# Cross and ragged attention take split queries and keys from SBUF: masked key copies in place of a DRAM round trip

## The chip, the cores and the metric
One Trainium2 chip, all 8 cores, each with 4 of the 32 batches (data parallel, no exchange). The metric is the device time of the slowest core in microseconds.

## The reference
For each batch x is 128 tokens by 256 features. Three layers with attention, one without, then experts:

```
x += tanh(g0) * cross(LN(x), ctx)      # 16 heads of 16, keys and values from ctx (128 tokens)
x += tanh(g1) * ragged(LN(x))          # 8 heads of 32; token slice e uses only the first 256 / 2**e features
x += tanh(g2) * LN(x) * decayed_sum(ctx*ctx)
x += tanh(g3) * relative(LN(x))        # 16 heads of 16, softmax((q k + q pos[shifted]) / 4) v, then
                                       # top-4 of 32 experts: relu(x2 @ keys[e]) @ values[e] * gate[e]
```

All three attentions compute, for each head h, `softmax(q_h k_h^T) v_h` over 128 queries and 128 keys. Queries and keys are needed more exactly than one fp16 number holds, so they are used as a pair high + low.

## The kernel before, in words
Features lie on partitions for the projections: `queries_keys` (L687, products in L684) leaves K and Q transposed in PSUM bank 3, feature by token, two tiles of 128 features. `high_parts` (L888, ACT, L901 or L897) writes fp16 high parts into `qk_parts`, `low_parts` (L1075, DVE, L1085 or L1080) the fp16 remainders. A head is 16 (or 32) of the 128 partitions, and the kernel wants all operands of a head on one partition set: `store_parts` (L533, three DMAs, L539 and L542) writes the parts to `qk_scratch` in DRAM four times over, and `load_stack` (L544, L550) reads them back so that in `qk_stack` 64 (cross, relative) or 128 partitions (ragged) hold the four combinations of high and low of one head. `scores` (L737, L748) then needs one product of 128 columns per head, four for a unit of four heads into one PSUM bank. There are three slots of `qk_stack` (`STACKS`), two of `qk_parts` and of `qk_scratch`.

Work is cut into 12 steps, cross of batches 0 to 3, then ragged, then relative (n = 0 to 11), with 4, 2 and 4 units. A unit goes through scores, `maxima` (DVE, L1093), `exps` (ACT, L920), `transposes` (PE, L758), `copy_pT` (DVE L1099 or ACT L927) and `values` (PE, L769); a step ends with `inverses`, `norm_heads`, `output` (L784) and `update` (L1120, L1123, L1125). Norms alternate DVE (L1006, L1008, L1016, L1040, L1046) and POOL (`rstd`, L604, L606). A relative step also multiplies its stacked queries with the positions (`rel_products`, L734), copies them (ACT, L912), and sends them through `rel_scratch` (stored at L555, loaded with a shift of one per row at L565) before its scores can add them (L746).

The experts' weights come in 16 chunks through four staging buffers (`stage_weights`, L530, L531); POOL multiplies each by a power of two (L627), ACT writes the high part (L952), POOL the low part (L634). `hidden` (L818, L831) and `outputs` (L836, L852) run over the chunks twice, first for batches 0 and 1, once both of their relative steps are done, then for 2 and 3.

The order on each engine is fixed at build time by `timetable` (L155): every stage has an engine, a duration, inputs and, for DMAs, a transfer time; a list scheduler takes, among the stages that could start within `PATIENCE` of each other, the one with the longest remaining way (plus `HASTE` per step, L125, and less 60,000 for stages of the weights). Engines then run these lists in order and wait on semaphores. The stages `fetch` (weights of the later layers, `FETCHES`, L137) and `stage` share SP's queue with `store` and `load`. `scale_wq` (POOL, L647, L651) scales the query weights of the ragged and relative layer once they have landed.

Of the kernel before, what the change touches and what calls it, by code (L numbers as in the profile page):

```python
# [20 lines left out]
ALU = mybir.AluOpType  # L21
# [15 lines left out]
STACKS = 3  # L37
CHUNK = 2
# [116 lines left out]
def timetable():  # L155
# [33 lines left out]
    for n in range(STEPS):  # L189
# [31 lines left out]
        for u in range(units(n)):  # L221
# [12 lines left out]
            add("pe", "scores", n, u, 1080 if rel else 240, [("load", n, 0), ("rel_load", n, u)] + ([("exp", *unit(user))] if user >= 0 else []))  # L234
# [120 lines left out]

def norm_index(i, n):

    return sum(kind(j) >= min(i, RELATIVE) for j in range(n + 1))
# [25 lines left out]
def build(nc, a, out):  # L384
    with ExitStack() as ctx:
# [40 lines left out]
        parts, stack = sb("qk_parts", [P, 2, 2, 2, KT * S], F16), sb("qk_stack", [P, STACKS, 2, GROUPS, KT, S], F16)  # L426
# [51 lines left out]
        qk_done, qk_hi, qk_split, parts_stored, stack_loaded = sem("qk_done"), sem("qk_hi"), sem("qk_split"), sems("parts_stored", 2), sems("stack_loaded", STACKS)  # L478
        v_done, v_copied = sem("v_done"), sem("v_copied")
# [18 lines left out]
        with nc.Block() as block:  # L498
            @block.sync
            def _(sp):  # L500
# [32 lines left out]
                def store_parts(n):  # L533

                    if n >= 2:
                        sp.wait_ge(stack_loaded[(n - 2) % STACKS], 16 * ((n - 2) // STACKS + 1))
                    sp.wait_ge(qk_split, n + 1)
                    q, k = qk_scratch[n % 2][0], qk_scratch[n % 2][1]
                    sp.dma_start(k.rearrange("p (i j) w -> p i (j w)", i=2),  # L539
                                 parts[:, n % 2, 1].rearrange("p j w -> p (j w)").unsqueeze(1).to_broadcast([P, 2, 2 * KT * S])).then_inc(parts_stored[n % 2], 16)  # L540
                    for j in range(2):
                        sp.dma_start(q[:, j:TERMS:2], parts[:, n % 2, 0]).then_inc(parts_stored[n % 2], 16)  # L542

                def load_stack(n):  # L544

                    if n >= STACKS:
                        sp.wait_ge(scores_done, unit_index(n - STACKS + 1, 0))
                    sp.wait_ge(parts_stored[n % 2], 48 * (n // 2 + 1))
                    src = bass.AP(qk_scratch[n % 2], 0, [[D, P], [32 * TERMS * D, 2 * GROUPS], [1, D]])
                    sp.dma_start(stack[:, n % STACKS].rearrange("p q u k s -> p (q u) (k s)"), src).then_inc(stack_loaded[n % STACKS], 16)  # L550
# [108 lines left out]
            def _(pe):  # L659
# [61 lines left out]
                def half(n, p):  # L721

                    return slice(0, P) if kind(n) == RAGGED else slice(p * (P // 2), (p + 1) * (P // 2))

                def rel_products(n, h):
# [4 lines left out]
                    if h == 0:  # L730
                        pe.wait_ge(stack_loaded[n % STACKS], 16 * (n // STACKS + 1))
                    wait(pe, rel_copied, j)
                    for i, (r, t, p, head) in enumerate(members(n, h // 2)[2 * (h % 2):2 * (h % 2) + 2]):
                        ins = nc.tensor.matmul(bF[:, i * RELP:(i + 1) * RELP], stack[half(n, p), n % STACKS, 0, r, t, :], pos[half(n, p), r, t, :], start=True, stop=True)  # L734
# [503 lines left out]
```

## Time and profile before
| | us |
|---|---|
| median of three runs (lowest, highest) | 302.76 (298.95, 303.38) |
| span of the profiled execution, slowest core | 300.6 |
| spans of the eight cores | 289.5 to 300.6 |
| busy: PE, DVE, ACT, POOL | 242.0, 205.3, 150.9, 107.2 |

The profile is of one execution, on its slowest core (core 5). Its span runs from the first to the last instruction; the times of the runs also hold what lies around that, and the trace gives no other time of its own for that execution. Busy time is the time in which an engine had at least one instruction under way.

### The profile page before, as it was taken

To read this page: it belongs to the slowest core of one execution; us is meant where nothing else is said; L and a number is where in the kernel's file an instruction comes from. 1 tells how busy PE (TensorE), PEld (TensorE's weight loads), DVE (VectorE), ACT (ScalarE), POOL (GpSimd) and SP (SyncE) were. 2 spreads that over 40 slices of the span, in tenths; PEclk is the share of its full clock that TensorE was granted. 3 is DMA by queue.
4 is the path that set the end of the run, shared out by engine and by line. 5 is a ranking of instruction groups with operands and counts; after the bars stand their busy time and mean duration, and the time that the engine had idled before them with its cause. 6 is when DMAs were issued, how large, how long until landed. Compare 5 with 4: busy or idle time off the path is not lost.

```text
span 300.6 us, 5867 instructions; the slowest of 8 cores (289.5 to 300.6 us)
## 1 busy us (share of the span) xinstructions
PE 242.0 (81%) x1880; PEld 176.9 (59%) x1880; DVE 205.3 (68%) x548; ACT 150.9 (50%) x543; POOL 107.2 (36%) x155
## 2 busy tenths in 40 slices
PE   0456794997764668749978997999999999999994
PEld 0445562766553547316434546577766779788883
DVE  1343685897879784943732484767677899988886
ACT  2033993888965556535954675543464333221220
POOL 3143127786795776783755142000000020000000
PEclk9979999899999897966975895999999999999999
DMA  5888899522889655899995366242331000100001
GB/s 96 228 244 257 245 222 271 161 72 77 198 274 262 168 145 159 237 258 226 261 273 128 105 175 176 75 137 70 105 108 37 2 0 3 35 2 0 2 3 35
DMA packets 57629, 41.58 MB, mean 138 GB/s; under 512 B 2944, under 2 KB 56448, under 8 KB 57472
## 3 DMA queue, kind: packets, MB, share of 16 engines
q1 hardware_dynamic: 57168, 41.13, 49.9%
q8 instruction: 16, 0.26, 0.4%
q14 instruction: 13, 0.11, 0.2%
q10 hardware_dynamic: 432, 0.08, 0.1%
HBM read 25.47 MB, written 15.73 MB: 137 GB/s over the span
## 4 chain that ended last, share of the span: by engine, by line
PE 51%; DMA 21%; DVE 14%; issue 5%; SPq 3%; ACT 3%; POOL 1%; DVEq 0%; ACTq 0%
PE bank L831 13%; PE bank L852 11%; PE bank L684 7%; DMA rel_shifted<-rel_scratch 5%; PE bank L746 5%; DMA qk_stack<-qk_scratch 5%; PE bank L758 4%; DMA rel_scratch<-rel_rows 4%; DMA ctxT<-in_ctxT 3%; DMA relative_weights<-in_relative_weights 3%; PE bank L748 3%; DVE t L1170 2%; PE bank L769 2%; PE bank L784 2%; PE bank L711 1%
## 5 line engine op out<-in xcount | busy, mean ns | idle before, releaser
L920 ACT ACTIVATE probs<-bank,neg_max 128x128 f32<-128x128 f32 x160 | 56.3, 368 | 23.7 <-DVE neg_max L1093 20.6
L1170 DVE SCALAR_TENSOR_TENSOR t<-bank,gate,t 128x256 f32<-128x256 f32 x124 | 53.1, 476 | 10.3 <-PE bank L852 8.0
L1093 DVE TENSOR_REDUCE neg_max<-bank 128x4 f32<-128x512 f32 x40 | 27.2, 685 | 27.2 <-PE bank L748 23.4
L972 ACT ACTIVATE hT_hi<-bank 128x512 f16<-128x512 f32 x32 | 19.1, 598 | 51.4 <-PE bank L852 36.3
L604 POOL TENSOR_TENSOR var<-mean_var,eps 128x1 f32<-128x1 f32 x28 | 6.9, 247 | 89.0 <-DVE mean_var L1008 88.6
L852 PE MATMUL bank<-vals_hi,hT_hi 128*128 128x256 f16 x128 | 35.0, 273 | 1.2 <-DVE t L1170 0.7
L852 PE MATMUL bank<-vals_hi,hT_lo 128*128 128x256 f16 x128 | 34.9, 273 | 0.0
L852 PE MATMUL bank<-vals_lo,hT_hi 128*128 128x256 f16 x128 | 34.9, 273 | 0.0
L920 ACT ACTIVATION_READ_ACCUMULATOR probs<-bank,neg_max 128x1 f32 x160 | 33.1, 207 | 0.0
L912 ACT ACTIVATE rel_rows<-bank 128x512 f32<-128x512 f32 x32 | 19.1, 598 | 18.9 <-DMA rel_scratch<-rel_rows 11.4
L758 PE MATMUL bank<-shape_constants,probs 128*128 128x128 f32 x160 | 26.1, 292 | 0.5 <-ACT probs L920 0.3
L748 PEld LDWEIGHTS bank<-qk_stack 64*128 64x128 f16 (+1 forms) x160 | 9.6, 99 | 28.2 <-issue 19.5
L1157 DVE SCALAR_TENSOR_TENSOR hT_lo<-bank,hT_hi 128x512 f16<-128x512 f32 x32 | 21.8, 683 | 5.2 <-ACT hT_hi L972 5.2
L831 PE MATMUL bank<-x2T_hi,keys_hi 128*128 128x256 f16 x128 | 25.0, 277 | 0.4 <-DVE hT_lo L1157 0.4
L831 PE MATMUL bank<-x2T_lo,keys_hi 128*128 128x256 f16 x128 | 24.9, 277 | 0.0
L831 PE MATMUL bank<-x2T_hi,keys_lo 128*128 128x256 f16 x128 | 24.8, 276 | 0.0
L748 PE MATMUL bank<-qk_stack 64*128 64x128 f16 (+1 forms) x160 | 16.1, 229 | 8.8 <-DMA qk_stack<-qk_scratch 7.3
L746 PE MATMUL bank<-rel_shifted,shape_constants 128*128 128x512 f32 x32 | 20.2, 717 | 1.5 <-DMA rel_shifted<-rel_scratch 1.5
L758 PEld LDWEIGHTS bank<-shape_constants,probs 128*128 128x128 f32 x160 | 18.3, 146 | 4.4 <-issue 2.0
L734 PE MATMUL bank<-pos_stack,qk_stack 64*128 64x256 f16 x64 | 13.3, 290 | 8.5 <-ACT rel_rows L912 7.6
L769 PE MATMUL bank<-probsT,v 128*32 128x128 f32 x320 | 16.3, 286 | 4.6 <-DVE probsT L1099 4.4
L1099 DVE COPY probsT<-bank 128x512 f32<-128x512 f32 x28 | 19.0, 682 | 1.2 <-PE bank L769 0.8
(132 smaller groups left out, 503.1 us busy)
## 6 DMA issues: line engine op xcount, KB each, us to landing
rel_scratch<-rel_rows SPq DMA_DIRECT2D x16, 512.0 KB, 4.5
qk_stack<-qk_scratch SPq DMA_DIRECT2D x12, 512.0 KB, 6.7
rel_shifted<-rel_scratch SPq DMA_DIRECT2D x16, 256.0 KB, 4.3
qk_scratch<-qk_parts SPq DMA_DIRECT2D x12, 256.0 KB, 2.8
qk_scratch<-qk_parts SPq DMA_DIRECT2D x24, 128.0 KB, 2.9
keys_staged<-in_keys SPq DMA_DIRECT2D x24, 128.0 KB, 4.7
vals_staged<-in_values SPq DMA_DIRECT2D x12, 256.0 KB, 5.4
cross_weights<-in_cross_weights SPq DMA_DIRECT2D x2, 512.0 KB, 10.2
```

The lines of the kernel that those rows point to most:

```text
L684: ins = nc.tensor.matmul(ps[:, t, :], w[:, k, t * P:(t + 1) * P], src[:, k, :], start=(k == 0), stop=(k == KT - 1))
L746: nc.tensor.matmul(banks[score_bank(k)][:], m["ident"], bd[:, u].rearrange("p h s -> p (h s)"), start=True, stop=False)
L748: ins = nc.tensor.matmul(banks[score_bank(k)][:, i * S:(i + 1) * S], stack[half(n, p), n % STACKS, 0, r, t, :], stack[half(n, p), n % STAC ...
L758: ins = nc.tensor.transpose(banks[pT_bank(k)][:, i * S:(i + 1) * S], pr[:, k % 2, i, :], m["ident"])
L769: ins = nc.tensor.matmul(psY[32 * r:32 * r + 32, t, :], v[:, b, p, t * P + 32 * r:t * P + 32 * r + 32], prT[:, k % 2, i, :], start=(p == 0 ...
L831: ins = nc.tensor.matmul(banks[hidden_bank(q)][:, j * width:(j + 1) * width], keys[kp][:, k, CHUNK * c + j, :], x2p[xp][:, k, group * widt ...
L852: ins = nc.tensor.matmul(banks[bank][:, t * D:(t + 1) * D], hT[q % 2][hp][:, j * width + t * P:j * width + (t + 1) * P], vals[vp][:, e, :] ...
L912: nc.scalar.activation(relrow[:, u % 2, 2 * i:2 * i + 2, :], bF[:].rearrange("p (h r) -> p h r", h=2), ACT.Copy).then_inc(rel_copied, 1)
L920: ins = nc.scalar.activation(pr[:, k % 2, i, :], banks[score_bank(k)][:, i * S:(i + 1) * S], ACT.Exp, bias=nmax[:, k % 2, i:i + 1], accum_ ...
L1093: nc.vector.tensor_reduce(nmax[:, k % 2], banks[score_bank(k)][:].rearrange("p (h s) -> p h s", h=4), AX, ALU.max, negate=True).then_inc(m ...
L1157: nc.vector.scalar_tensor_tensor(hT[q % 2][1][:], banks[hidden_bank(q)][:], 0.0, hT[q % 2][0][:], ALU.max, ALU.subtract).then_inc(h_ready, 1)
L1170: nc.vector.scalar_tensor_tensor(acc[:, b], part, own, acc[:, b], ALU.mult, ALU.add).then_inc(y_added, 1)
```

## The change
For cross and ragged steps, nothing goes to DRAM any more. `scores` takes the queries straight from `qk_parts` as the stationary operand (128 features by 128 queries, all heads of a tile), and as the moving operand 512 columns: four copies of the keys, each multiplied with a column of 0 and 1 that keeps only the partitions of one head. Three such products (high-high, high-low, low-high) add up in one bank. The copies are made by a new stage on DVE, `mask` (two parts for a cross step, one for a ragged one, four multiplications of 512 fp16 elements in each), and kept in memory that is free at that time: the cross ones in `rel_shifted` and the first two slots of `qk_stack`, the ragged ones in the last eight experts of `keys_hi` and `keys_lo`. The masks are two reductions over blocks of the identity. `qk_parts` has three slots. Relative steps store and load as before, with slots counted by batch; their first load waits for all cross scores, and the high split of the last four weight chunks waits for all ragged scores. The buffers `hT` of the experts move into `ctxT`. The planner gets the new stage with 800 ns a part and 700 ns in place of 240 for a unit's scores.

```diff
+SLOTS = 3
+BLOCKS = 8
...
-        add("act", "high", n, 0, 530 if rel else 1000, [("qk", n, 0), ("store", n - 2, 0)])
+        user = n - SLOTS
+        add("act", "high", n, 0, 530 if rel else 1000, [("qk", n, 0)] + ([("store", user, 0) if kind(user) == RELATIVE else ("scores", user, units(user) - 1)] if user >= 0 else []))
...
-        add("sp", "store", n, 0, 1950, [("low", n, 0), ("load", n - 2, 0)], moves=1460, last=360)
-        add("sp", "load", n, 0, 500, [("store", n, 0), ("scores", n - STACKS, units(n - STACKS) - 1)], moves=1460)
+        for part in range((2, 1, 0)[layer]):
+            add("dve", "mask", n, part, 800, [("low", n, 0)] + ([("scores", n - 2, units(n) - 1)] if b >= 2 else []))
+        if rel:
+            early = [("load", n - 2, 0)] if b >= 2 else []
+            add("sp", "store", n, 0, 1950, [("low", n, 0)] + early, moves=1460, last=360)
+            add("sp", "load", n, 0, 500, [("store", n, 0), ("scores", n - STACKS, units(n - STACKS) - 1) if b >= STACKS else ("scores", step(CROSS, B - 1), 3)], moves=1460)
...
-            add("pe", "scores", n, u, 1080 if rel else 240, [("load", n, 0), ("rel_load", n, u)] + ([("exp", *unit(user))] if user >= 0 else []))
+            operands = ("load", n, 0) if rel else ("mask", n, u % 2 if layer == CROSS else 0)
+            add("pe", "scores", n, u, 1080 if rel else 700, [operands, ("rel_load", n, u)] + ([("exp", *unit(user))] if user >= 0 else []))
...
-            add("act", "split_high", c, i, 530, [("scale", c, i)])
+            add("act", "split_high", c, i, 530, [("scale", c, i)] + ([("scores", step(RAGGED, B - 1), 1)] if (c + 1) * CHUNK > E - 2 * GROUPS else []))
...
-        parts, stack = sb("qk_parts", [P, 2, 2, 2, KT * S], F16), sb("qk_stack", [P, STACKS, 2, GROUPS, KT, S], F16)
+        parts, stack = sb("qk_parts", [P, SLOTS, 2, 2, KT * S], F16), sb("qk_stack", [P, STACKS, 2, GROUPS, KT, S], F16)
...
+        cross_masks, ragged_masks = sb("cross_masks", [P, BLOCKS]), sb("ragged_masks", [P, GROUPS])
+        per_block = lambda flat, blocks: flat.rearrange("p (g i w) -> p g i w", g=blocks, i=2)
+        cross_keys = [per_block(bd[:].rearrange("p u h s -> p (u h s)").bitcast(F16), BLOCKS), per_block(stack[:, 0:2].rearrange("p n q u k s -> p (n q u k s)"), BLOCKS)]
+        ragged_keys = [keys[i][:, :, E - 2 * GROUPS:] for i in range(2)]
...
-        hT = [[sb(f"hT{i}_{part}", [P, B * S], F16) for part in ("hi", "lo")] for i in range(2)]
+        hT = [[ctxT[:, 2 * i + part].rearrange("p k s -> p (k s)").bitcast(F16) for part in range(2)] for i in range(2)]
...
-                    if n >= STACKS:
-                        sp.wait_ge(scores_done, unit_index(n - STACKS + 1, 0))
-                    sp.wait_ge(parts_stored[n % 2], 48 * (n // 2 + 1))
...
+                    b = batch(n)
+
+                    sp.wait_ge(scores_done, unit_index(n - STACKS + 1 if b >= STACKS else step(RAGGED, 0), 0))
+                    sp.wait_ge(parts_stored[b % 2], 48 * (b // 2 + 1))
...
+                def terms(n, u):
+
+                    slot, (t, p) = batch(n) % 2, (u // 2, u % 2) if kind(n) == CROSS else (u, 0)
+                    cols = slice(t * S, (t + 1) * S)
+                    for i, j in ((0, 0), (0, 1), (1, 0)):
+                        if kind(n) == CROSS:
+                            own = cross_keys[slot][:, p::2, j, cols]
+                        else:
+                            own = ragged_keys[slot].rearrange("p k (g e) s -> p k g (e s)", g=2)[:, :, :, (2 * j + t) * S:(2 * j + t + 1) * S]
+                        yield parts[:, n % SLOTS, 0, i, cols], own
...
                 def scores(n, u):
-                    k = unit_index(n, u)
-                    pe.wait_ge(stack_loaded[n % STACKS], 16 * (n // STACKS + 1))
-
-                    wait(pe, probs_ready, last_in_bank(score_bank, k) + 1)
...
+                    k, b = unit_index(n, u), batch(n)
+                    user, bank = last_in_bank(score_bank, k), banks[score_bank(k)]
+                    wait(pe, probs_ready, user + 1)
...
+                        pe.wait_ge(keys_masked, masked_count(n, u))
+                        for i, (q, own) in enumerate(terms(n, u)):
+                            ins = nc.tensor.matmul(bank[:], q, own, start=(i == 0), stop=(i == 2))
...
-                    wait(act, parts_stored[n % 2], 48 * (n // 2))
+                    if n >= SLOTS:
+                        if kind(n - SLOTS) == RELATIVE:
+                            b = batch(n - SLOTS)
+                            act.wait_ge(parts_stored[b % 2], 48 * (b // 2 + 1))
+                        else:
+                            act.wait_ge(scores_done, unit_index(n - SLOTS + 1, 0))
...
+                    if (c + 1) * CHUNK > E - 2 * GROUPS:
+                        act.wait_ge(scores_done, unit_index(step(RELATIVE, 0), 0))
...
+                    dve.wait_ge(ident_loaded, 16)
+                    nc.vector.tensor_reduce(cross_masks[:], m["ident"].rearrange("p (g d) -> p g d", g=BLOCKS), AX, ALU.max).then_inc(masks_set, 1)
+                    nc.vector.tensor_reduce(ragged_masks[:], m["ident"].rearrange("p (g d) -> p g d", g=GROUPS), AX, ALU.max).then_inc(masks_set, 1)
...
+                def mask_keys(n, part):
+
+                    b = batch(n)
+                    if b == part == 0:
+                        dve.wait_ge(masks_set, 2)
+                    dve.wait_ge(qk_split, n + 1)
+                    if b >= 2:
+                        dve.wait_ge(scores_done, unit_index(n - 1, 0))
+                    own = parts[:, n % SLOTS, 1].rearrange("p i w -> p (i w)")
+                    for r in range(GROUPS):
+                        if kind(n) == CROSS:
+                            dst, mask = cross_keys[b % 2][:, 2 * r + part].rearrange("p i w -> p (i w)"), cross_masks[:, 2 * r + part:2 * r + part + 1]
+                        else:
+                            dst, mask = ragged_keys[b % 2][:, r // 2, 4 * (r % 2):4 * (r % 2) + 4].rearrange("p e s -> p (e s)"), ragged_masks[:, r:r + 1]
+                        ins = nc.vector.tensor_scalar(dst, own, mask, None, ALU.mult)
+                    ins.then_inc(keys_masked, 1)
```

Moved buffers, renamed slots (`n % 2` becomes `n % SLOTS` or `b % 2`) and the waits in `rel_products` and `store_parts` that follow from them are left out above.

## Rows read from the trace of the kernel before

**Rows 1.** The page: busy tenths in 40 slices of 7.5 us

```profile
PE   0456794997764668749978997999999999999994
...
DVE  1343685897879784943732484767677899988886
...
DMA  5888899522889655899995366242331000100001
```

**Rows 2.** Stretches: length, busy PE, PEld, DVE, ACT, POOL (instructions), PEclk, DMA share, GB/s

```profile
17.30:28.60 11.30, 7.45 (x41) 6.10 (x41) 4.01 (x15) 3.60 (x12) 5.05 (x8) 0.85 0.79 225
...
60.00:78.00 18.00, 15.14 (x152) 11.45 (x152) 15.84 (x42) 15.38 (x65) 13.66 (x18) 1.00 0.32 93
...
17.30:118.50 101.20, 74.41 (x619) 57.11 (x620) 72.94 (x199) 68.50 (x294) 63.09 (x89) 0.93 0.71 197
```

**Rows 3.** The chain of waits, 17 to 47 us: start us, us, what

```profile
17.34 0.61 SPq L539
...
18.63 2.99 DMA qk_scratch<-qk_parts
...
21.63 6.91 DMA qk_stack<-qk_scratch
...
28.59 0.41 PE bank L748 x8
...
38.52 8.40 DMA relative_weights<-in_relative_weights
```

**Rows 4.** The timeline of DVE at 49 us: start us, us, engine, operation, idle before

```profile
49.33 0.62 DVE L1016 TENSOR_SCALAR t<-x_all,mean_var,rstd 128x256 f32<-128x256 f32 x1 [3.26 <-POOL rstd L606]
```

**Rows 5.** The timeline of DVE and PE, ragged steps: low parts, scores, waits for stacks

```profile
62.61 1.11 DVE L1085 SCALAR_TENSOR_TENSOR qk_parts<-bank,cols,qk_parts 128x128 f16<-128x128 f32 x4
...
72.16 0.40 PE L748 MATMUL bank<-qk_stack 128*128 128x128 f16 x4
...
83.96 0.40 PE L748 MATMUL bank<-qk_stack 128*128 128x128 f16 x4 [2.63 <-DMA qk_stack<-qk_scratch]
...
96.78 1.03 PE L748 MATMUL bank<-qk_stack 128*128 128x128 f16 x8 [3.50 <-DMA qk_stack<-qk_scratch]
...
107.32 0.40 PE L748 MATMUL bank<-qk_stack 128*128 128x128 f16 x4
```

**Rows 6.** DMA issues of the page: count, KB each, median us from issue to landing

```profile
rel_shifted<-rel_scratch SPq DMA_DIRECT2D x16, 256.0 KB, 4.3
...
cross_weights<-in_cross_weights SPq DMA_DIRECT2D x2, 512.0 KB, 10.2
```

**Rows 7.** DVE: the timeline at 19 us; L1016: min/median/max ns; L1016 in a stretch

```profile
18.95 0.35 DVE L998 TENSOR_SCALAR rows<-rows,tanh_gates 128x256 f32<-128x256 f32 x1 [1.00 <-DMA shape_constants<-in_fixed]
...
19.22 0.35 DVE L999 TENSOR_SCALAR shape_constants<-shape_constants,tanh_gates 128x256 f32<-128x256 f32 x1
...
L1016 DVE TENSOR_SCALAR t<-x_all,mean_var,rstd x4: 412/870/1242, 49.3 to 80.6; 128x256 f32<-128x256 f32 x4
...
17.30:118.50 101.20, 10.75 (x14) 0.93 0.71 197
```

**Rows 8.** The timeline of POOL: first weight chunk, keys of chunk 12

```profile
41.29 1.04 POOL L627 TENSOR_TENSOR keys_staged<-keys_staged,key_scale 128x512 f32<-128x512 f32 x1 [6.82 <-DMA vals_staged<-in_values]
...
153.68 1.16 POOL L634 TENSOR_TENSOR keys_lo<-keys_staged,keys_hi 128x512 f16<-128x512 f32 x1 [2.27 <-ACT keys_hi L952]
```

**Rows 9.** The timeline of PE, and its chain: products of 128 and 256 columns

```profile
41.02 0.39 PE L748 MATMUL bank<-qk_stack 64*128 64x128 f16 x4
41.34 0.66 PE L758 MATMUL bank<-shape_constants,probs 128*128 128x128 f32 x4
...
261.56 1.31 PE bank L852 x12
```

**Rows 10.** The chain of waits in the relative steps

```profile
124.95 8.97 DMA rel_shifted<-rel_scratch
...
152.15 6.98 DMA rel_shifted<-rel_scratch
```

More of the change, by code:

```diff
@@ L353, in ragged_regions, with masked_count @@
     return [(0, P, 0, 2 * SL), (0, D // 4, 2 * SL, 3 * SL), (0, D // 8, 3 * SL, 4 * SL), (1, P, 0, SL)]
+def masked_count(n, u):
+    return 2 * n + 1 + (u % 2) if kind(n) == CROSS else 2 * B + batch(n) + 1
 def norm_index(i, n):
@@ L730, in rel_products @@
                     if h == 0:
[L731 removed]
+                        pe.wait_ge(stack_loaded[batch(n) % STACKS], 16 * (batch(n) // STACKS + 1))
                     wait(pe, rel_copied, j)
                     for i, (r, t, p, head) in enumerate(members(n, h // 2)[2 * (h % 2):2 * (h % 2) + 2]):
[L734 removed]
+                        ins = nc.tensor.matmul(bF[:, i * RELP:(i + 1) * RELP], stack[half(p), batch(n) % STACKS, 0, r, t, :], pos[half(p), r, t, :], start=True, stop=True)
@@ L747, in scores @@
-                    for i, (r, t, p, h) in enumerate(members(n, u)):
-                        ins = nc.tensor.matmul(banks[score_bank(k)][:, i * S:(i + 1) * S], stack[half(n, p), n % STACKS, 0, r, t, :], stack[half(n, p), n % STACKS, 1, r, t, :],
-                                               start=not rel, stop=not rel or i == 3)
+                    k, b = unit_index(n, u), batch(n)
+                    user, bank = last_in_bank(score_bank, k), banks[score_bank(k)]
+                    wait(pe, probs_ready, user + 1)
@@ new lines, in scores @@
+                    if kind(n) == RELATIVE:
+                        pe.wait_ge(stack_loaded[b % STACKS], 16 * (b // STACKS + 1))
+                        pe.wait_ge(rel_loaded[u], 16 * (b + 1))
+                        nc.tensor.matmul(bank[:], m["ident"], bd[:, u].rearrange("p h s -> p (h s)"), start=True, stop=False)
+                        for i, (r, t, p, h) in enumerate(members(n, u)):
+                            ins = nc.tensor.matmul(bank[:, i * S:(i + 1) * S], stack[half(p), b % STACKS, 0, r, t, :], stack[half(p), b % STACKS, 1, r, t, :], start=False, stop=i == 3)
+                    else:
+                        pe.wait_ge(keys_masked, masked_count(n, u))
+                        for i, (q, own) in enumerate(terms(n, u)):
+                            ins = nc.tensor.matmul(bank[:], q, own, start=(i == 0), stop=(i == 2))
@@ L896, in high_parts @@
                         for i, ps in enumerate((psQ, psK)):
-                            ins = nc.scalar.activation(parts[:, n % 2, i, 0].rearrange("p (k s) -> p k s", k=KT), ps, ACT.Copy)
+                            ins = nc.scalar.activation(parts[:, n % SLOTS, i, 0].rearrange("p (k s) -> p k s", k=KT), ps, ACT.Copy)
                     else:
@@ L900, in high_parts @@
                             for t in range(KT):
-                                ins = nc.scalar.activation(parts[:, n % 2, i, 0, t * S:(t + 1) * S], ps[:, t, :], ACT.Identity, bias=bias[:, t:t + 1])
+                                ins = nc.scalar.activation(parts[:, n % SLOTS, i, 0, t * S:(t + 1) * S], ps[:, t, :], ACT.Identity, bias=bias[:, t:t + 1])
                     ins.then_inc(qk_hi, 1)
@@ L1078, in low_parts @@
                         for i, ps in enumerate((psQ, psK)):
-                            hi, lo = (parts[:, n % 2, i, part].rearrange("p (k s) -> p k s", k=KT) for part in range(2))
+                            hi, lo = (parts[:, n % SLOTS, i, part].rearrange("p (k s) -> p k s", k=KT) for part in range(2))
                             ins = nc.vector.tensor_tensor(lo, ps, hi, ALU.subtract)
@@ L1172, in add_outputs @@
                             nc.vector.scalar_tensor_tensor(acc[:, b], part, own, x[:, b], ALU.mult, ALU.add).then_inc(y_added, 1)
-                stage = dict(scale_queries=lambda n, u: scale_queries(), constants=lambda n, u: constants(), norm=norms, low=lambda n, u: low_parts(n), copy_v=lambda n, u: copy_v(n), max=maxima, copy_pT=copy_pT, inverses=lambda n, u: inverses(n),
+                stage = dict(scale_queries=lambda n, u: scale_queries(), constants=lambda n, u: constants(), norm=norms, low=lambda n, u: low_parts(n), mask=mask_keys, copy_v=lambda n, u: copy_v(n), max=maxima, copy_pT=copy_pT, inverses=lambda n, u: inverses(n),
                              heads=lambda n, u: norm_heads(n), update=lambda n, u: update(n), source=lambda n, u: update_end(n), pos_low=lambda n, u: position_low(),
```

32 lines of the change are left out of this document (15 added, 17 removed).

## Prediction, made before the changed kernel was run

> **What bounds the kernel now.** I read the 40 slices first [rows 1], to see which engine is full when. PE is full only from about 190 us on; before that no engine is, and in the third and fourth slices (15 to 30 us) DVE and PE are slack while the DMA engines run at 8 to 9 tenths. The table by stretches [rows 2] puts numbers to it: from 17.3 to 118.5 us, where the low parts of relative batch 1 are made, DVE is busy 72.9 of 101.2, PE 74.4, ACT 68.5, and of the 11.3 us before the first scores DVE works 4.0. The kernel ends with a fixed amount of PE work (from the first hidden product at 186 us to 294: the experts and what is left of two relative steps), which starts when relative 0 and 1 are done. A gain must come from in front of 186 us.
>
> What sets the time there is read from the chain of waits [rows 3]: the low parts of cross 0 end at 17.3 us; then issues, a store of 3.0 us, a load of 6.9, and scores only at 28.59. Later a weight load lies on the chain, with 8.4 us [rows 3]; POOL's `scale_wq` stands behind it, and DVE waits 3.26 us for the rstd queued behind that [rows 4]. For ragged 0 the low parts end at 63.7 and scores start at 72.16; PE twice stands 2.6 and 3.5 us for a loaded stack [rows 5].
>
> **Part by part.**
> *Removed: the round trip of eight steps.* Per step four issues on SP's queue (0.61 for the first, together some 2.2 us) and two transfers (3.0 and 6.9 us for the first step) [rows 3]. On the chain of batch 0: 28.59 - 17.3 = 11.3 us become four masks, 1.2 us at 0.30 each (below): 10.1 gained. For ragged 0, 8.5 us become 1.2 plus contention 1.8: 5.5. The load of relative_qk was issued at 38.52, behind a store that had waited for DVE [rows 3]; SP's queue has no such wait now. The loads up to it, of which [rows 6] show the largest, sum to 5.3 MB; at the 225 GB/s of [rows 2] these take 24 us from the start of the stream, and with its slower first part I put the landing near 28 instead of 46.9: DVE's 3.3 us go. Sum 18.9 us for that chain, if engines are free to follow it.
>
> *Added: 48 masks on DVE* (4 cross steps x 2 parts x 4, 4 ragged steps x 4), 512 fp16 elements, SBUF to SBUF, with one pointer scalar. The trace has none of that kind. Nearest from below is L998, as many bytes (256 f32) and the same kind of scalar: 353 ns, the next one starts 0.27 us later. From above L1016 beside a busy POOL, 1.24 us [rows 7]. I take 0.30 while POOL is quiet, nearest to L998. POOL's influence: L1016 takes 0.40 us alone, but 10.75 us for 14 up to 118.5 us; two of them are cross norms at 0.40, so the other 12 take 0.83 each, an excess of 0.43, and beside them POOL runs multiplications and subtractions of 1.04 to 1.16 us [rows 7, 8]. The 16 ragged masks pay it, 6.9 us; the cross ones come before POOL begins its weights (41.3 us before [rows 8]) and pay nothing. 48 x 0.30 + 6.9 = 21.3 us of DVE. The ends are 13 (48 x 0.27) and 60 (48 x 1.24).
>
> *Where DVE has room.* Batches can't pass each other: the planner lets each kind of stage run in the order of the steps (the `after` of L168), so relative 1's low parts stand behind all low parts and now all masks of cross and ragged. I therefore make the sum there, at 118.5 us. Of DVE's 72.9 us before it, about 5 can be done later (maxima, evictions and reciprocals of ragged 2 and 3, an estimate: ten instructions between the 0.35 and 0.62 us of [rows 4, 7]). 72.9 - 5 + 21.3 = 89.2 us of work. The best stretch before is 88% full (15.8 of 18, 60 to 78 us); with the transfers gone from between I take 93%: 96 us in place of 101.2, so 5 are gained. The 18.9 us of the chain are thus not all to be had: DVE is late next. The ends are in the rivals.
>
> *PE:* four products of 128 columns, 0.32 us from their start to that of what follows, become three of 512. Twelve products of 256 columns take 1.31 us, so 512 columns 0.218 and a unit 0.65 [rows 9]: 24 x 0.33 = +7.9 us. From 17.3 to 118.5 us PE is idle 26.8 us, which hides it; without that cover it costs 7.9, and as no product gets shorter it can't gain. PE's two waits of 6.1 us [rows 5] become waits for DVE.
>
> *Relief of the relative stretch:* its chain has two shifted loads of 8.97 and 6.98 us against a median of 4.3 [rows 6, 10], 7.3 in excess. With 8 MB less to move and the experts' weights staged earlier, I take half, 4 us; the ends are 0 and 7.3.
>
> *At nothing:* two reductions of 128 elements for the masks (at most L998's 0.35 us each [rows 7]) in DVE's time before the first low parts, where it is less than half busy [rows 1]; uncovered, 0.7. The third slot of parts: ACT's `high` now waits for the scores three steps back instead of a store; for relative 1 these are ragged 2's, issued at 96.8 us [rows 5], 20 before it; if DVE makes them late, that is DVE's term. `load_stack` of relative 0 waits for all cross scores, long done. The high split of the last four weight chunks waits for the last ragged scores, 107.3 us [rows 5], and the keys of chunk 12 are split at 153.7 [rows 8]; should weights come to run 46 us ahead, POOL has 8 parts of 2.2 us left behind that wait, still ahead of the experts.
>
> *Sum:* 5 + 4 = 9 us. The profiled execution has a span of 300.6; the median of the runs is 302.76, 2.2 above it. 302.8 - 9 = 294.
>
> **The rivals.**
> *DVE has the room (285).* Masks cost 0.27 and POOL's operations fall between them: 67.9 + 13 = 80.9 us, at 93% 87, so 14 gained, within the chain's 18.9; with relief 4, 302.8 - 18 = 285. For it: DVE's 7.3 idle us of 11.3 before the first scores [rows 2], and L998. Against: L1016's mean.
> *DVE takes the place of the transfers (303).* 89.2 us packed at the best 88% seen are 101.4: nothing gained in front; the relief is eaten by part of PE's 7.9. For it: every engine runs a fixed list, and a miss of the plan stalls all. Against: the transfers were behind many of these misses.
> *The port shared with POOL, slower (310).* The masks stand four in a row. If each of 24 (the ragged ones and 8 of cross 3) waits out one POOL operation and costs L1016's 1.24 us, they make 29.8, with 24 x 0.30 = 7.2 together 37.0: 67.9 + 37.0 = 104.9, at 93% 112.8, 11.6 late; less relief 4, 302.8 + 7.6 = 310. It makes the change a loss from a mean of 0.62 us per mask, start to start: (0.93 x 105.2 - 67.9) / 48. For it: L1016's maxima of 1.24; against: the same line has 0.40 beside them [rows 7]. The Trainium skill has this as a rule (SBUF — State Buffer, section "SBUF: two separate sides"): a VectorE operation in a two-port mode and a GpSimd operation lock each other out for a whole instruction. By it, the trace agrees, with 1.24 against 0.40 us.
>
> **How the numbers follow.** The forecast, 294, has 0.37, its own range being 288 to 300; room on DVE 0.27; no gain 0.20; the port 0.16. About 2% (6 us) is what a measurement of this kernel can tell. Faster by more: 0.27 and 0.6 of 0.37, so 0.49. Slower by more (over 308.8): most of the port case, and a tail of no gain, 0.15. Within: 0.36. The range leaves out the fastest end of the room case and the slower half of the port case: 280 to 311.
>
> **What would show it.** Right: first scores near 19 us; no stack load before relative 0; relative's scale_wq before 32 us; masks 0.3 us apart beside a quiet POOL, some 0.7 in the ragged steps; DVE over 90% busy from 17 us to the low parts of relative 1, and these near 113; first hidden product near 177; PE full from there on for some 108 us as before. Wrong: a mean mask over 0.62 us; low parts of relative 1 after 118 or before 106; a distance from them to the first hidden product that isn't between 60 and 68 us (67.5 before), by which relief is judged.

## The result: slower by 6%

| | before | changed |
|---|---|---|
| median us (lowest, highest; runs) | 302.15 (298.95, 303.38; 5) | 320.1 (317.94, 321.75; 5) |
| ratio, 95% interval | | 1.0593 [1.0497, 1.0689] |
| span of the profiled execution | 300.6 | 319.8 |
| first hidden product | 186.0 | 203.9 |

The forecast was 294.0 in a range of 280 to 311. (Ratios, here and below, and what is called a clean median leave disturbed runs out, so they differ a little from the quotient of the medians.) In the changed kernel the lines are L1130 and L1125 for `low_parts`, L1147 for the masks, L784 for the new scores, L1155 for the maxima, L960 for the exponentials, L1061 for the norms' TENSOR_SCALAR (L1016 before), L819 for `output`, L1182 for the update of a cross step.

The page after; it answers to [rows 1]:

```profile
span 319.8 us, 5840 instructions; the slowest of 8 cores (308.3 to 319.8 us)
...
PE   0575599797875939678878967999999999999994
...
DVE  1388958987899797774524645357777699988886
...
DMA  5999100262622030695697905430444000100001
```

DMA has gone quiet (33.19 MB moved instead of 41.58), DVE has 8 tenths in the third and fourth slice where it had 4 and 3, and the block of full PE starts at 200 us instead of 187.5 (the slices are now 8.0 us long, not 7.5). The stretches, as in [rows 2], with that before the first hidden product:

```profile
17.30:28.60 11.30, 7.89 (x46) 6.54 (x47) 10.53 (x27) 3.42 (x14) 6.16 (x9) 1.00 0.97 299
...
17.30:132.20 114.90, 88.03 (x590) 61.23 (x590) 96.44 (x245) 69.27 (x295) 69.49 (x94) 0.88 0.36 101
132.20:203.90 71.70, 57.26 (x298) 30.43 (x299) 36.09 (x103) 39.03 (x123) 31.72 (x41) 0.74 0.67 191
```

The low parts of relative 1 end at 132.2 (before 118.5, forecast 113.3). Up to there DVE has 96.4 us of work in 114.9, 84%. From there to the first hidden product it is 71.7 us (67.5 before, 63.5 forecast), and behind it 115.9 (114.6 before). The forecast's span was 291.6 (300.6 - 9), so the miss is 28.2 us: 18.9 in front of the low parts, 8.2 behind them and 1.3 in the last block (0.2 too much, as the forecast rounded its 5.2 us in front to 5).

DVE in the first steps (start us, us, operation, idle before):

```profile
21.83 1.12 DVE L1130 SCALAR_TENSOR_TENSOR qk_parts<-bank,cols,qk_parts 128x128 f16<-128x128 f32 x4 [0.70 <-ACT qk_parts L941]
22.99 3.02 DVE L1147 TENSOR_SCALAR qk_stack<-qk_parts,cross_masks 128x512 f16<-128x512 f16 x4
25.93 0.68 DVE L1155 TENSOR_REDUCE neg_max<-bank 128x4 f32<-128x512 f32 x1
26.53 2.24 DVE L1147 TENSOR_SCALAR qk_stack<-qk_parts,cross_masks 128x512 f16<-128x512 f16 x4
...
34.23 3.79 DVE L1147 TENSOR_SCALAR rel_shifted<-qk_parts,cross_masks 128x512 f16<-128x512 f16 x4
```

The scores of cross 0 are there early: PE starts them at 20.45, before at 28.59 [rows 3]. But DVE's list has the low parts and four masks of cross 1 in front of cross 0's first maximum, and these four masks take 3.0 us, not 1.2. The maximum comes at 25.93 (29.02 before): of the 8.1 us gained at the scores, 5.0 are lost again one stage later. POOL, beside and behind it:

```profile
25.82 1.84 POOL L668 TENSOR_TENSOR ctx_squares<-ctx_squares 128x256 f32<-128x256 f32 x3
27.75 1.50 POOL L674 TENSOR_SCALAR ragged_weights<-ragged_weights 128x512 f32<-128x512 f32 x1
...
29.33 1.04 POOL L650 TENSOR_TENSOR keys_staged<-keys_staged,key_scale 128x512 f32<-128x512 f32 x1
...
31.23 1.49 POOL L674 TENSOR_SCALAR relative_weights<-relative_weights 128x512 f32<-128x512 f32 x1 [0.87 <-DMA relative_weights<-in_relative_weights]
32.69 1.04 POOL L650 TENSOR_TENSOR vals_staged<-vals_staged,val_scale 128x512 f32<-128x512 f32 x1
...
55.46 0.31 POOL L662 MEMSET xnT<- 128x256 f32 x1 [17.60 <-DVE x_all L1182]
```

POOL works in nearly all of 22.4 to 37.9 us, on sums and squares and, ahead of the forecast, on the weights. Then it stands 17.6 us: its list has the zeroing for ragged 0, which waits for cross 0's update, and that update comes at 54.9 (43.0 before). The masks by the name of what they write (min/median/max ns):

```profile
L1147 DVE TENSOR_SCALAR rel_shifted<-qk_parts,cross_masks x16: 335/345/1125, 17.2 to 39.3; 128x512 f16<-128x512 f16 x16
L1147 DVE TENSOR_SCALAR qk_stack<-qk_parts,cross_masks x16: 340/732/1236, 23.0 to 63.7; 128x512 f16<-128x512 f16 x16
L1147 DVE TENSOR_SCALAR keys_hi<-qk_parts,ragged_masks x8: 346/1123/1247, 78.5 to 102.8; 128x512 f16<-128x512 f16 x8
L1147 DVE TENSOR_SCALAR keys_lo<-qk_parts,ragged_masks x8: 338/342/1125, 90.5 to 119.5; 128x512 f16<-128x512 f16 x8
```

Their sum is 27.4 us, 0.57 each.

### The profile page after: what moved, and what is told of

The parts are those of the page before. It is cut to its first block, busy times and chain, and to the rows that moved or that the text cites. A ratio compares the mean times of both kernels' runs of the same rounds, so it can differ in the third digit from the quotient of the medians.

```text
span 319.8 us, 5840 instructions; the slowest of 8 cores (308.3 to 319.8 us)
## 1 busy us (share of the span) xinstructions
PE 260.7 (82%) x1856; PEld 182.5 (57%) x1856; DVE 228.6 (71%) x598; ACT 151.6 (47%) x543; POOL 108.2 (34%) x155
## 2 busy tenths in 40 slices
DMA packets 42781, 33.19 MB, mean 104 GB/s; under 512 B 2432, under 2 KB 41600, under 8 KB 42624
## 4 chain that ended last, share of the span: by engine, by line
PE 51%; DVE 21%; DMA 12%; issue 8%; ACT 5%; SPq 2%; POOL 0%; DVEq 0%; ACTq 0%
PE bank L866 12%; PE bank L887 11%; PE bank L707 7%; DMA rel_shifted<-rel_scratch 4%; PE bank L793 4%; PE bank L778 4%; DMA rel_scratch<-rel_rows 3%; PE bank L784 3%; DMA ctxT<-in_ctxT 3%; DVE qk_stack L1147 3%; PE bank L768 2%; DVE t L1232 2%; PE bank L819 2%; PE bank L734 2%; DVE neg_max L1155 2%
## 5 line engine op out<-in xcount | busy, mean ns | idle before, releaser
L960 ACT ACTIVATE probs<-bank,neg_max 128x128 f32<-128x128 f32 x160 | 56.5, 369 | 31.9 <-DVE neg_max L1155 28.4
L887 PE MATMUL bank<-vals_hi,ctxT 128*128 128x256 f16 x256 | 49.2, 273 | 1.2 <-DVE t L1232 0.8
L1014 ACT ACTIVATE ctxT<-bank 128x512 f16<-128x512 f32 x32 | 19.1, 598 | 52.4 <-PE bank L887 36.4
L1155 DVE TENSOR_REDUCE neg_max<-bank 128x4 f32<-128x512 f32 x40 | 27.3, 686 | 22.7 <-PE bank L780 16.5
L887 PE MATMUL bank<-vals_lo,ctxT 128*128 128x256 f16 x128 | 34.9, 273 | 0.0
L960 ACT ACTIVATION_READ_ACCUMULATOR probs<-bank,neg_max 128x1 f32 x160 | 33.2, 207 | 0.0
L887 PEld LDWEIGHTS bank<-vals_hi,ctxT 128*128 128x128 f16 x256 | 25.2, 98 | 6.5 <-issue 2.9
L793 PE MATMUL bank<-shape_constants,probs 128*128 128x128 f32 x160 | 28.0, 303 | 0.1
L1219 DVE SCALAR_TENSOR_TENSOR ctxT<-bank,ctxT 128x512 f16<-128x512 f32 x32 | 21.8, 682 | 6.2 <-ACT ctxT L1014 6.2
L793 PEld LDWEIGHTS bank<-shape_constants,probs 128*128 128x128 f32 x160 | 21.2, 157 | 6.2 <-issue 3.7
L768 PE MATMUL bank<-pos_stack,qk_stack 64*128 64x256 f16 x64 | 15.3, 329 | 5.7 <-ACT rel_rows L952 3.4
L629 POOL TENSOR_TENSOR rstd<-var,minushalf 128x1 f32<-128x1 f32 x28 | 15.9, 568 | 2.2
L657 POOL TENSOR_TENSOR vals_lo<-vals_staged,vals_hi 128x512 f16<-128x512 f32 x12 | 14.1, 1175 | 5.9 <-ACT vals_hi L994 5.9
```

Source lines behind the costliest of these rows:

```text
L793: ins = nc.tensor.transpose(banks[pT_bank(k)][:, i * S:(i + 1) * S], pr[:, k % 2, i, :], m["ident"])
L887: ins = nc.tensor.matmul(banks[bank][:, t * D:(t + 1) * D], hT[q % 2][hp][:, j * width + t * P:j * width + (t + 1) * P], vals[vp][:, e, :] ...
L960: ins = nc.scalar.activation(pr[:, k % 2, i, :], banks[score_bank(k)][:, i * S:(i + 1) * S], ACT.Exp, bias=nmax[:, k % 2, i:i + 1], accum_ ...
L1014: nc.scalar.activation(hT[q % 2][0], banks[hidden_bank(q)][:], ACT.Relu).then_inc(h_hi, 1)
L1155: nc.vector.tensor_reduce(nmax[:, k % 2], banks[score_bank(k)][:].rearrange("p (h s) -> p h s", h=4), AX, ALU.max, negate=True).then_inc(m ...
L1219: nc.vector.scalar_tensor_tensor(hT[q % 2][1], banks[hidden_bank(q)][:], 0.0, hT[q % 2][0], ALU.max, ALU.subtract).then_inc(h_ready, 1)
```

## Experiments

Two theories stood at the start. *Order*: the engines' fixed lists are bad. `HASTE`, twelve numbers that the change kept, had been right for the old stages and is wrong for the new ones. *Port*: DVE's masks and POOL's operations stand in each other's way, and the masks cost too much whatever the order. All ratios are to the kernel before on the same chip.

### A new list, and the two works without one

e1, the changed kernel with a list searched with the planner:

```diff
-HASTE = [-5000, 0, 0, -2000, -5000, 0, 5000, 2000, 5000, 0, 0, 0]
+HASTE = [-3000, -3000, -3000, -3000, -5000, -2000, -1000, -5000, -5000, -2000, 10000, -3000]
```

> Changed kernel with other HASTE numbers only: the same instructions in another fixed order on each engine. In the changed kernel HASTE is still the list of the kernel before, and it sets the order. Order theory (a list of order that no longer fits the new stages costs most of the 18 us): about 306 us, first hidden product near 190 in place of 204. Port theory (48 masks cost DVE 27.4 us in place of some 14, because they and POOL's operations lock each other out): the masks stay as dear, 314 us or more.

**296.5 us (294.5 to 301.7), ratio 1.000 [0.9927, 1.0072].** Not one instruction is another, and the 5.9% (some 18 us) came back through the order alone, more than the order theory's 306 us had asked for. (The two medians, 320.1 and 296.5, lie 23.6 us apart, but they come from two chips.)

e6, the kernel before with `HASTE = [-2000, 1000, 0, -2000, -5000, 0, -2000, -1000, 5000, 1000, 0, 0]`:

> The kernel before with only its HASTE list replaced by one that the planner prefers for it (its planned end 241.6 instead of 243.3). If the loss of the change is that a list chosen for the old work was kept (order), the old list is already a good one here: 298 to 304 us, ratio 0.99 to 1.01. If any newly chosen list is worth what it was worth in the changed kernel (some 20 us), so that the changed kernel's recovery says nothing of the change: 280 to 290.

**297.6 us, 1.0047 [0.9991, 1.0104]:** the old list was good for the old work. e10, the changed kernel, one number:

```diff
-HASTE = [-5000, 0, 0, -2000, -5000, 0, 5000, 2000, 5000, 0, 0, 0]
+HASTE = [0, 0, 0, -2000, -5000, 0, 5000, 2000, 5000, 0, 0, 0]
```

> The changed kernel, with one number of the old HASTE list set back: the first entry, -5000 for cross step 0, becomes 0. If the old list costs its time because it tells the planner to put cross 0's last stages behind everything of steps 1 and 2 (harmless while cross 0 waited for transfers, late now): cross 0's output and update come some 10 us earlier (update near 43 instead of 54.9), POOL's wait behind ragged 0's zero goes, and the kernel is at 300 to 308 us. If no single place is at fault, and only a whole new list helps: 312 to 320.

**309.5 us, 1.0156 [1.0053, 1.026]:** one number carries a large part of the loss. By the ratios it is three quarters (5.9% become 1.6%); by the clean medians on that chip, 309.5 against 300.0, 3.2% are left and it is about half. The time lies between the two expectations (300 to 308, 312 to 320), but the trace is as the first has it. 17.3 to 45 us before, then changed, then e10, and the timeline of e10:

```profile
17.30:45.00 27.70, 22.06 (x183) 16.70 (x184) 16.14 (x45) 18.05 (x85) 8.59 (x11) 0.94 0.86 239
```

```profile
17.30:45.00 27.70, 19.21 (x104) 13.47 (x104) 22.81 (x53) 12.90 (x61) 14.47 (x16) 0.88 0.55 169
```

```profile
17.30:45.00 27.70, 24.86 (x183) 17.82 (x184) 25.08 (x70) 20.03 (x96) 12.01 (x17) 1.00 0.59 174
```

```profile
21.83 1.34 DVE L1155 TENSOR_REDUCE neg_max<-bank 128x4 f32<-128x512 f32 x2 [0.70 <-PE bank L784]
...
24.24 1.91 DVE L1147 TENSOR_SCALAR qk_stack<-qk_parts,cross_masks 128x512 f16<-128x512 f16 x4
...
40.46 0.47 DVE L1182 SCALAR_TENSOR_TENSOR x_all<-bank,tanh_gates,x_all 128x256 f32<-128x256 f32 x1
...
40.98 0.31 POOL L662 MEMSET xnT<- 128x256 f32 x1 [4.55 <-DVE x_all L1182]
```

With the old list PE and ACT get through 104 and 61 instructions in this stretch, with the one number changed 183 and 96; DVE is busier in both than before. Cross 0's first maxima come at 21.8 instead of 25.9, its update at 40.5 instead of 54.9, and POOL's wait is 4.6 instead of 17.6. Up to the low parts of relative 1 (at 120.0) DVE has 88.7 us of work, not 96.4, and nearly all of that difference is masks: the 48 take 20.1 us here instead of 27.4. So the order also sets how many masks fall beside a working POOL, and the two theories are not separate. As I read it, an urgency of -5000 did no visible harm while cross 0 waited for its transfers (no run shows the kernel before with this number alone changed); without them it puts the end of cross 0 behind work of cross 1, 2 and 3.

e11 (changed kernel) and e12 (before), both with `HASTE = [0] * 12`:

> The changed kernel with all twelve HASTE entries at 0, so with a list tuned for neither. Order theory: a list fitted to other work is worse than none, so this is well below 320: 300 to 310 us. If 320 is simply what the changed work costs with an ordinary order and the new lists found rare good ones: 315 to 322.

> The kernel before with all twelve entries at 0: what its own list had been worth. Together with the run of the changed kernel without a list it compares the two at an order tuned for neither. If the change itself is worth nothing either way, both come out within 2% of each other, some 303 to 310 us. If the change itself loses, this one stays near 300 while the other is over 310.

**e11 310.7 us, 1.0213 [1.0087, 1.0339]; e12 305.3, 1.0129 [1.0067, 1.0191].** By the ratios the two are 0.8% apart without a list, within their intervals. Their clean medians on the one chip, 310.7 (309.1 to 313.0) and 305.4 (304.5 to 306.6), are 1.7% apart and do not overlap. So without a tuned list the changed work may cost up to 1.7%, but not 6%; e11 itself ends just over its first range (300 to 310).

Two more plans for the changed kernel, masks planned longer and the list searched for that. e7: 1400 ns for four, `[3000, 2000, 2000, -1000, -3000, 1000, 0, -2000, -2000, -5000, 8000, -1000]`; e13: 2000 ns, `[2000, 2000, 0, -3000, -2000, 5000, -2000, -5000, -5000, -5000, 10000, 0]`:

```diff
-            add("dve", "mask", n, part, 800, [("low", n, 0)] + ...
+            add("dve", "mask", n, part, 1400, [("low", n, 0)] + ...
```

> The changed kernel with four masks planned at 1400 instead of 800 and the HASTE list chosen for that. Order theory: a plan nearer to the 2.2 us that four masks take, so as good as the first new list or a little better, 290 to 298 us. Mask price theory (DVE is full, the order can't help further): 296 to 300, like the first new list.

> The changed kernel with four masks planned at 2000, near what the trace shows for them (2.2 to 2.3 us), and the list chosen for that; the planner's own end is later (251.5 against 242.5) only because the masks are counted longer. If a plan with true durations is what the order lacked: below the 293.9 us of the plan with 1400, 286 to 292. If the plan's exact durations matter little once the list fits: 293 to 299.

**e7 293.9 us, 0.9932 [0.9877, 0.9986]; e13 301.6, 0.99 [0.9773, 1.0026].** A truer duration did not make a better order: e13's 301.6 us is later than both of its ranges (286 to 292, 293 to 299), though that chip was slower (clean median of the kernel before 300.0), and its ratio's interval holds e1's and e7's.

### What the masks cost

e3 (old list) and e8 (list of e1) write 8 columns of each mask; left out is the masking, the scores read unmasked keys. The instructions stay, and so do their waits:

```diff
-                        ins = nc.vector.tensor_scalar(dst, own, mask, None, ALU.mult)
+                        ins = nc.vector.tensor_scalar(dst[:, 0:8], own[:, 0:8], mask, None, ALU.mult)
```

> Changed kernel in its own order; each mask instruction treats 8 of 512 columns and the products read the unmasked keys from qk_parts (leaves the masking out, the work of all else stays). Theory that DVE's mask time is the cost: some 20 us of DVE go, the time falls to 300 to 304 us. Order theory: the list still sends first updates late, 311 us or more. The difference is the price of the masks in the present order.

> The new list of e1 with masks of 8 columns in place of 512, and score products that read the keys unmasked; left out is the masking. If the masks' DVE time (27 us with the waits on POOL) is what holds the changed kernel back once its order is good: 12 us or more below e1's 296.5, so 285 or less. If the masks are mostly hidden and the limit is elsewhere (the chain through ACT, PE, POOL's weights): 290 to 296.

**e3 314.0 us (309.4 to 329.1), too scattered for a ratio; e8 290.2, 0.9804 [0.970, 0.9909].** Neither run takes the masks off DVE. In e3 the 48 small instructions still take 21.4 us (27.4 whole), in e8 13.7 (20.4 in e1):

```profile
L1147 DVE TENSOR_SCALAR rel_shifted<-qk_parts,cross_masks x16: 215/224/1085, 17.5 to 39.4; 128x8 f16<-128x8 f16 x16
L1147 DVE TENSOR_SCALAR qk_stack<-qk_parts,cross_masks x16: 216/634/1198, 25.1 to 61.9; 128x8 f16<-128x8 f16 x16
L1147 DVE TENSOR_SCALAR keys_hi<-qk_parts,ragged_masks x8: 224/871/1151, 75.5 to 97.3; 128x8 f16<-128x8 f16 x8
```

(These rows are e3's.) One of 8 columns takes 0.22 us by itself and up to 1.20 beside POOL, nearly what a whole one takes. So e3 tells little of a kernel without masks. It does show that with 6.0 us fewer of them most of the loss stays (clean median 311.1 against 296.5, 4.9%), and cross 0's update is still at 53.9. In e8 6.7 us of mask time less gave 2%, some 6 us. With the new list mask time therefore costs about one for one, as far as the two intervals tell; the expectation that read 290 to 296 as "mostly hidden" took for granted that all 27 us would go.

e9 moves all of them to ACT (four planned at 2200, list `[-5000, 8000, 0, -2000, -5000, 2000, 2000, -2000, 1000, -3000, 10000, 0]`), e14 only the ragged ones (cross planned at 1400, list `[1000, 2000, 1000, -2000, 0, -1000, 1000, -3000, -5000, -8000, 1000, -1000]`):

```diff
-                        ins = nc.vector.tensor_scalar(dst, own, mask, None, ALU.mult)
+                        ins = nc.scalar.activation(dst, own, ACT.Copy, scale=mask)
```

> All masks moved from DVE to ACT, planned at 2200 for four, with the HASTE list chosen for that. Port theory: ACT has no operation that waits for POOL's, each mask takes about 0.6 us and DVE gets 27 us back; ACT is 60% busy in front of the relative stretch and has room: 285 to 295 us. Order theory with ACT on the chain (high parts, exponentials behind the masks, as the planner has it: end 249.6 against 243.3): 300 to 310.

> Cross masks stay on DVE (planned at 1400 for four), the 16 ragged masks run on ACT (planned at 2200), with the list chosen for that. Port theory: the masks beside POOL's weight work are the dear ones, so this is the best of all, 285 to 291 us. If what counts is the order and both places are about equal: 292 to 297, like the runs with all masks on DVE (293.9) or all on ACT (295.4).

**e9 295.4 us, 0.998 [0.9929, 1.0031]; e14 292.4, 0.9881 [0.9833, 0.9929].** e14 has the lowest ratio of the kernels here that compute everything, 1.2% under the kernel before, but its interval overlaps e7's and, at its end, e9's, and each has a list of its own. Its 292.4 us lies in the range of its second expectation (292 to 297), not of the first, which held the ragged masks for the dear ones (285 to 291). On ACT a mask takes 0.70 to 0.79 us, and ACT becomes the full engine (99.9 us busy of 113.7 in e9). e9's 295.4 us is just over its first range (285 to 295), far from the second (300 to 310).

### What POOL beside DVE costs

POOL's scaling and splitting of the experts' weights is cut to 8 columns (left out: most of it; the experts' products read the high parts in every pass), in e4 (changed, old list), e5 (before), e15 (plan of e7), e16 (before, list of e6), e17 (as e8, so also without the masking) and e18 (masks on ACT, as e9):

```diff
-                    nc.gpsimd.tensor_tensor(w, w, power[:].to_broadcast([P, CHUNK * D]), ALU.mult).then_inc(weights_scaled, 1)
+                    nc.gpsimd.tensor_tensor(w[:, 0:8], w[:, 0:8], power[:].to_broadcast([P, 8]), ALU.mult).then_inc(weights_scaled, 1)
...
-                    nc.gpsimd.tensor_tensor(lo, scaled_w, hi, ALU.subtract).then_inc(lo_split, 1)
+                    nc.gpsimd.tensor_tensor(lo[..., 0:8], scaled_w[..., 0:8], hi[..., 0:8], ALU.subtract).then_inc(lo_split, 1)
```

> Changed kernel in its own order; POOL scales and splits only 8 of 512 columns of each weight chunk, and the experts read the high part twice (leaves most of the weight preparation out). Port theory: every mask takes 0.34 us (0.27 start to start), 13 us of DVE less, time 306 to 309. Order theory: masks get cheap all the same, but the time stays at 314 or more. A twin of the kernel before tells how much of the fall is common to both.

> Kernel before with the same cut of POOL's weight preparation. L1016 and its like lose their waits, some 5 us of DVE before 118 us that was not full: 298 to 301 us. If port theory is the whole story, changed and before with this cut differ by less than 8 us; under the order theory they still differ by 14 or more.

> The changed kernel with the plan of e7 (293.9 us) and POOL's scaling and splitting of the experts' weights cut to 8 columns each; left out is most of that scaling and splitting. Port theory: the cut gives 12 us or more, as in the changed kernel with the old list (15.9): 282 or less. Order theory: it gives what it gave the kernel before (5.4): 286 to 290.

> The kernel before with its other list (e6, 297.6 us, ratio 1.0047) and POOL's scaling and splitting cut to 8 columns; left out is most of that work. If DVE is not what bounds the kernel before, whatever its order: the cut gives about 5 us again, ratio 0.98 to 0.99. If the first pair was a matter of that one order: 10 us or more, ratio 0.97 or less.

> e8 (new list, masks of 8 columns, ratio 0.9804) with the POOL cut as well; left out are the masking and most of the scaling and splitting. If DVE bounds the changed kernel and the masks put it there, then with the masks gone the cut is worth what it is in the kernel before, some 5 us: ratio 0.96 to 0.97. If the cut's worth has nothing to do with the masks' load (POOL's work is late for somebody else): 12 us or more, ratio 0.94 or less.

> e9 (all masks on ACT, ratio 0.998) with the POOL cut; left out is most of the scaling and splitting. DVE has only 78 us of work of 114 up to 131 us there. If DVE as the bound is what makes the cut dear: 5 us, ratio 0.98 to 0.985. If not: 12 us or more, ratio 0.96 or less.

| kernel | ratio whole | with the cut [interval] | the cut gives |
|---|---|---|---|
| before | 1 | e5 0.9845 [0.971, 0.9981] | 1.6% |
| before, other list | 1.0047 | e16 0.9869 [0.9731, 1.0007] | 1.8% |
| changed, old list | 1.0593 | e4 1.017 [1.0062, 1.0278] | 4.2% |
| changed, plan of e7 | 0.9932 | e15 0.9464 [0.9406, 0.9521] | 4.7% |
| changed, masks of 8 columns | 0.9804 | e17 0.9614 [0.9507, 0.972] | 1.9% |
| changed, masks on ACT | 0.998 | e18 0.9917 [0.9826, 1.0009] | 0.6% |

Only where whole masks run on DVE does the cut give over 4%. (For e4 and e5 the clean medians, 304.2 and 295.0 against 296.5, make it 3.3% and 0.5%; the gap between the two is about the same.) e15 went against the expectation of the order theory (286 to 290; it was 280.5). e4 ended below both of its ranges (306 to 309, 314 or more), and e5 below its own (298 to 301). The two are 9.0 us apart, where the port theory had under 8 and the order theory 14 or more: in the old order both have a part. e18 ended above its first range (ratio 0.98 to 0.985), so with masks on ACT the cut gave even less than forecast. The stretch 17.3 to 131 us of the kernel before, of e7 and of e15:

```profile
17.30:131.00 113.70, 81.02 (x662) 60.43 (x662) 84.46 (x231) 73.87 (x307) 73.32 (x103) 0.94 0.72 198
```

```profile
17.30:131.00 113.70, 89.52 (x616) 61.16 (x616) 95.25 (x252) 72.75 (x301) 76.25 (x101) 0.91 0.42 125
```

```profile
17.30:131.00 113.70, 94.82 (x648) 63.34 (x649) 84.45 (x271) 78.57 (x322) 38.13 (x110) 0.91 0.53 156
```

The cut takes 10.8 us off DVE in e7's plan, with more instructions done, and 11.4 in the kernel before (84.5 to 73.0 in e5). Beside POOL both pay; but before, DVE had the time to spare. DVE's lines in e7, then in e15 (busy us, mean ns | idle before):

```profile
L1147 DVE TENSOR_SCALAR keys_lo<-qk_parts,ragged_masks 128x512 f16<-128x512 f16 x8 | 6.6, 883 | 0.0
L1147 DVE TENSOR_SCALAR qk_stack<-qk_parts,cross_masks 128x512 f16<-128x512 f16 x16 | 6.4, 459 | 0.0
L1147 DVE TENSOR_SCALAR rel_shifted<-qk_parts,cross_masks 128x512 f16<-128x512 f16 x16 | 5.2, 391 | 0.1
L1147 DVE TENSOR_SCALAR keys_hi<-qk_parts,ragged_masks 128x512 f16<-128x512 f16 x8 | 2.7, 404 | 0.0
...
L1061 DVE TENSOR_SCALAR t<-x_all,mean_var,rstd 128x256 f32<-128x256 f32 x4 | 3.5, 878 | 0.4 <-POOL rstd L629 0.4
```

```profile
L1147 DVE TENSOR_SCALAR keys_lo<-qk_parts,ragged_masks 128x512 f16<-128x512 f16 x8 | 2.3, 347 | 0.0
...
L1061 DVE TENSOR_SCALAR t<-x_all,mean_var,rstd 128x256 f32<-128x256 f32 x4 | 1.7, 424 | 0.4 <-POOL rstd L629 0.4
```

These eight masks take 883 ns beside POOL's weight work and 347 without it, these norms 878 and 424; over all 48 masks it is 20.9 and 14.5 us. So the port theory is right as a mechanism, and POOL's weight work costs some 3 to 5% where whole masks run on DVE, against 0.5 to 1.8% in the kernel before. It does not make the 6% by itself, since e15's partner e7 pays it and is still faster than before. With the old list it has a share: with POOL's work cut on both sides the change costs 3.3% (1.017 against 0.9845) and not 5.9%.

## Why the prediction was wrong, step by step

- **The step that failed: "with the transfers gone from between I take 93%"**, that is, that the order would be at least as well packed as the best stretch before. It was 84%. By the forecast's own sum, 96.4 us of work at 93% are 103.7 us and not 114.9: 11.2 us of the 18.9. The lists had been fitted to a kernel in which cross 0 waits 11 us, and I took from them only that batches can't pass each other. That one list with another's numbers may be worse than none (1.059 against 1.021 in e11) was not among my rivals; "a miss of the plan stalls all" stood under the case of 303 as a remark and had no price. Even the best orders tried, e7 and e14, come to 85 and 87% up to the low parts of relative 1 (89.9 us of 105.4, 82.4 of 94.4), and e10 to 86%, so 93% was out of reach in any order tried. By the same token the share itself moves little, 84 to 87%: what a fitted list gives back lies more in the work in front of the low parts (88.7 us in e10) and in the stretch behind them.
- **The masks, taken at 21.3 us, took 27.4** in this order, and DVE's work was 96.4 instead of 89.2: 7.8 us of the 18.9 at 93%. That the cross masks "pay nothing" was wrong: POOL adds biases, squares and scales weights from 22 us on, and with the loads gone its weights began at 29.3, not 41.3 [rows 8]. The range was right (13 to 60), and in fitted orders the sum is near the forecast (20.1 in e10, 20.9 in e7), though made up otherwise: the excess is an effect of the order too. The wrong-way threshold of 0.62 per mask was not reached with 0.57, and the kernel was slower all the same, as the order was missing from that formula.
- **The Trainium skill's rule** (SBUF — State Buffer, section "SBUF: two separate sides"), that a two-port VectorE operation and a GpSimd one lock each other out, had 0.16 as a rival at 310. The trace agrees: 347 ns against 883, and in e3 a mask of 8 columns takes 0.22 us or up to 1.20. Its mechanism is in the result, but the lock falls on the norms as much as on the masks; what the change did is to take away DVE's spare time, which had hidden it.
- **Relief of the relative stretch, taken at 4 us,** was -4.2. The two shifted loads on the chain did shrink (6.1 and 5.7 us against 8.97 and 6.98 [rows 10]), but the stretch got longer all the same. I put that down to a late and bunched order. In e7's order the stretch is 57.5 us, 10 shorter than before. TensorE's granted clock goes the same way: 0.74 in the stretch after the change, 0.79 before, 0.91 in e7. How much of it is relief, how much order and how much clock was not tried by itself.
- **PE's longer units, taken at +7.9 us and hidden,** were under-sized: a unit takes 0.73 us where two stand in a row and up to 1.48 elsewhere (forecast 0.65), and all 24 keep PE busy for 22.4 us where the old ones took 9.3, so +13.2. The new scores' line is 3.2% of the chain. Whether any of this lengthened the kernel was not tried by itself.
- **Right:** the removed round trip (first scores at 20.45, forecast near 19); no stack load ahead of relative 0; relative's `scale_wq` at 31.2 (forecast: before 32); the last block nearly fixed (115.9 against 114.6). The third slot, the two reductions and the waits at nothing show nowhere among the longer waits.
- The mark "low parts of relative 1 after 118 would be wrong" was met at 132.2, and the distance to the first hidden product, 71.7, lies outside 60 to 68.

How the change stands once the list is fitted to it: e1, e7 and e14 have 296.5, 293.9 and 292.4 us against 300.6, 298.3 and 297.7 of the kernel before on their chips, ratios 1.000, 0.993 and 0.988. The expected 9 us (3%) is reached by no kernel that computes everything; e8, with masks of 8 columns and so without the right scores, has 0.980. What stays open: which engine's list does the rest of the harm after the first number (e10 to e1, 1.6%); lists of single engines were not exchanged.

## What to carry to other kernels

An order fixed at build time belongs to the durations and waits that it was fitted to; when a change removes a wait, plan again with new tuning numbers for both kernels before judging it, and take the first steps' rows (who stands in front of the first maximum) as the test. When waits are taken off an engine and work is added, everything that slowed that engine without cost before has to be paid: add the contention of its other lines to the sum, not only that of the new one.

## What the runs showed of the hardware

A DVE multiplication of 512 fp16 elements by a scalar of each partition, SBUF to SBUF, takes 0.34 us alone and up to 1.25 beside POOL; cut to 8 elements it takes 0.22 alone and still up to 1.20 beside POOL (e3), so making such an instruction smaller hardly shortens that wait; the norms' TENSOR_SCALAR of 256 f32 elements goes from 0.42 to 0.88 on average. Halving POOL's busy time (76.3 to 38.1 us of 113.7) took 10.8 us off DVE. The same multiplication on ACT takes 0.70 to 0.79 us, with POOL's weight work (e9) as without it (e18); moving a third of the masks there (e14, 0.988) came out lower than moving all (e9, 0.998), each with its own list.
